# A hybrid attention network on eight cores: masks written by ScalarE, row maxima subtracted by VectorE in the first stack, a new order of instructions, and value pairs copied in 16 transfers

**Profile.** One profiled execution on the slowest core, in us unless ns is written; L12 is line 12 of the kernel. 1 busy time (PEld: TensorE's weight loads), 2 busy tenths in 40 slices (PEclk: granted clock), 3 DMA queues, 4 the chain that ended last, 5 costly groups with the idle time before them and its releaser, 6 DMA issues. The chain is left out here.

```text
span 1021.8 us, 35515 instructions; the slowest of 8 cores (1009.8 to 1021.8 us)
## 1 busy us (share of the span) xinstructions
PE 898.3 (88%) x14679; PEld 679.6 (67%) x14687; DVE 706.3 (69%) x1232; ACT 633.1 (62%) x1195; POOL 636.5 (62%) x544
## 2 busy tenths in 40 slices
PE   6879999999999999998799776799879889799975
PEld 2347887887888888886643223577767777677764
DVE  2679887687888888883117985577658677676741
ACT  3246877677777878775426533467656567567753
POOL 0569786687887787874202763568657677677630
PEclk9899999899999999998599998899989999999996
DMA  5623333334425234432010000334244423523310
GB/s 163 186 68 101 78 92 106 82 88 119 112 50 161 65 90 121 106 106 80 1 62 1 1 1 0 88 73 112 65 104 111 121 64 92 127 56 90 78 46 9
DMA packets 57031, 83.65 MB, mean 82 GB/s; under 512 B 10788, under 2 KB 28072, under 8 KB 56744
## 3 DMA queue, kind: packets, MB, share of 16 engines
q1 hardware_dynamic: 56872, 81.38, 30.4%
HBM read 37.11 MB, written 0.20 MB: 37 GB/s over the span
## 5 line engine op out<-in xcount | busy, mean ns | idle before, releaser
L981 POOL TENSOR_TENSOR qk_rows<-rot_products 128x512 f32<-128x512 f32 x168 | 220.4, 1313 | 73.1 <-DVE rot_products L823 70.6
L823 DVE TENSOR_TENSOR rot_products<-psum,rot_scaled 128x1024 f32<-128x1024 f32 x168 | 205.0, 1220 | 59.7 <-issue 33.2
L989 POOL TENSOR_TENSOR qk_rows<-qk_rows,rnorm 128x512 f32<-128x512 f32 x168 | 173.3, 1057 | 98.4 <-DVE rnorm L850 98.4
L445 PE MATMUL psum<-wqkv_hi,xs_hi 128*128 128x512 f32 x252 | 121.2, 481 | 21.8 <-DVE rot_products L823 12.8
L681 ACT ACTIVATE squares<-psum 128x512 f32<-128x512 f32 x168 | 100.1, 597 | 39.9 <-PE psum L449 37.5
L541 PEld LDWEIGHTS psum<-probs_t,v_pairs 64*64 64x64 f32 x5376 | 95.6, 139 | 44.0 <-issue 42.3
L541 PE MATMUL psum<-probs_t,v_pairs 64*64 64x32 f32 x5376 | 108.9, 225 | 10.2 <-issue 5.2
L830 DVE TENSOR_REDUCE sumsq<-squares 128x8 f32<-128x512 f32 x168 | 111.7, 677 | 1.2
L970 POOL TENSOR_TENSOR probs<-probs,rden 128x512 f32<-128x512 f32 x84 | 95.3, 1144 | 26.3 <-DVE rden L866 25.9
L449 PE MATMUL psum<-wqkv_hi,xs_lo 128*128 128x512 f32 x252 | 102.6, 407 | 0.6 <-POOL xs_lo L963 0.5
L446 PE MATMUL psum<-wqkv_lo,xs_hi 128*128 128x512 f32 x252 | 101.4, 403 | 0.6 <-issue 0.6
(11 more groups left out here) (154 smaller groups left out, 1667.3 us busy)
## 6 DMA issues: line engine op xcount, KB each, us to landing
v_pairs<-v_rows SPq DMA_DIRECT2D x252, 128.0 KB
wqkv_staged<-in_Wqkv SPq DMA_DIRECT2D x36, 512.0 KB, 4.5
v_pairs<-v_rows SPq DMA_DIRECT2D x168, 64.0 KB
wo<-in_Wo SPq DMA_DIRECT2D x12, 512.0 KB, 5.2
w<-in_W SPq DMA_DIRECT2D x12, 341.0 KB, 5.4
w<-in_W SPq DMA_DIRECT2D x12, 128.0 KB
mb_bc_pick<-in_mb_bc_pick SPq DMA_DIRECT2D x1, 1024.0 KB, 4.7
qk_scale<-in_qk_scale SPq DMA_DIRECT2D x1, 768.0 KB, 7.4
```

The source lines that it names most:

```text
L445: PE.matmul(bank_c, xh, hi, start=True, stop=False)
L823: V.tensor_tensor(m["mm"][:, c % 2, :, :].rearrange("p a (h e) -> p a h e", e=DH), ps, cos_sin, ALU.mult)\
L981: G.tensor_tensor(m["qk"][:, s % 2, c * CH:(c + 1) * CH].rearrange(half, a=2, e=DH // 2), cos, sin[:, :, ::-1, :], ALU.add).then_inc(S["ad ...
L989: G.tensor_tensor(part, part, m["rn"][:, s % 2, HC * c:HC * c + HC].unsqueeze(2).to_broadcast([P, HC, DH]), ALU.mult).then_inc(S["rot_done ...
```

**Old kernel.**

| what | value |
|---|---|
| time, median of 3 runs (lowest to highest) | 1025.47 us (1023.18 to 1028.55) |
| the profiled execution | 1023.87 us; span of its slowest core, core 4, 1021.8 us |
| busy share, PE / DVE / ACT / POOL | 88% / 69% / 62% / 62% |
| first stack, about 90 to 510 us | 24 steps |
| Mamba part, about 530 to 665 us | 16 states, scanned by VectorE |
| second stack, about 670 to 1021 us | 18 steps |
| mean granted TensorE clock, cores 0 to 7 | 0.947 to 0.965 |

**Computes.**

```python
qkv = x @ Wqkv;  q, k, v = split(qkv, 3, -1)          # 16 heads of 64
q = rotate(l2norm(q) * qs);  k = rotate(l2norm(k) * ksc)
# windows of 32 queries; each sees its own 32 keys and the 32 before them
bk2, bv2 = look(bk), look(bv)                          # pairs of windows
mask = (it < jb) | (it > jb + w) | (jb == -1)
sim = einsum('bhwie,bhwje->bhwij', bq, bk2) * 8.0
sim = where(mask, -finfo.max, sim)
attn = softmax(sim, -1)
out = einsum('bhwij,bhwje->bhwie', attn, bv2) @ Wo
x = mid = x + out
x = mid + (a * gelu(gate)) @ W2 + b2                   # a, gate from layernorm(mid) @ W1
```

**Modification.**

- ScalarE writes the mask into the score banks (`act_mask`, one activation a step for both banks), in both stacks; the two TensorE products of `pe_mask` are gone.
- In the first stack VectorE adds the negated maxima on the way from the score banks to `probs` (`dve_sub`), and the exp works in place in `probs`; the two TensorE products of `pe_shift` are left only in the second stack.
- The lists of parts of PE, ACT, DVE and POOL are in a new order in both stacks.
- `pe_warm` puts products with zeros (`pe_busy`) ahead of waits in the last step of each stack: 12 + 3 + 5 + 3 + 2 + 9 + 6 of them.
- The value pairs are copied in 16 transfers of 32 partitions a step.
- In the Mamba part the filling products between the real ones are gone, and the product for dt and its copies come ahead of those for z.
- Loads of `Wo` and of the MLP's weights are issued in two parts.

The diff, cut; the orders of ACT, of DVE in the second stack and of POOL are left out.

```diff
@@ -51,7 +51,7 @@
 THIRDS = 3
 WQ = 3 * INNER // THIRDS
 VP_SLOTS = 3
-PAIRS = 16 * 2 * (WPT + 1)
+PAIRS = 16 * 4 * WPT
 RSQ_OPS, NORM_OPS = 4, 5
 MASKED = -1e30
...
@@ -283,6 +283,13 @@
             PE.wait_ge(zeroed, 1)
             for _ in range(products):
                 PE.matmul(into, busy[:, 0:P], busy[:, :], start=True, stop=True)
+
+        def pe_warm(s, products):
+
+            last = STACKS[stack_of(s)][1] - 1
+            if s == last:
+                PE.wait_ge(S["v_ev"], 2 * last + 2)
+                pe_busy(products, bank[0])
...
@@ -486,20 +495,10 @@
                                     m["p"][:, 4 * g + i, :, :].rearrange("p a k -> p (a k)"), ident[:, :])
             last.then_inc(S["pT_mm"], 1)
 
-        def mask_of(s):
-
-            return masks[:, 1 if STEPS[s][1] == 0 else 0, :].unsqueeze(1).to_broadcast([P, HP, 2 * WIN])
-
-        def pe_mask(s):
-
-            for par in range(2):
-                wait(PE, S["exp_done"], s)
-                PE.matmul(s_ps[par], ident_b[:, :], mask_of(s), start=True, stop=False, skip_group_check=True)
-
         def pe_shift(s):
 
             PE.wait_ge(S["max_done"], s + 1)
-            if s == 0:
+            if s == STACKS[1][0]:
                 PE.wait_ge(ident_ready, 1)
             for par in range(2):
                 last = PE.matmul(s_ps[par], ident_r[:, :],
...
@@ -511,6 +510,7 @@
 
             t = STEPS[s][1]
             if half == 0:
+                PE.wait_ge(S["mask"], s + 1)
                 PE.wait_ge(S["qkT_ev"], 4 * s + 4)
             for hp in range(4 * half, 4 * half + 4):
                 for par in range(2):
@@ -529,6 +529,7 @@
 
 
             if q == 0:
+                pe_warm(s, 3)
                 PE.wait_ge(vp_sem[s % VP_SLOTS], vp_count(s))
                 PE.wait_ge(S["pT_ev"], 2 * s + 2)
                 if s > STACKS[stack_of(s)][0]:
...
@@ -589,62 +596,60 @@
             (first, end), on = STACKS[k], steps_of(k)
             if k == 0:
                 for step in range(first - 1, end + 3):
-                    on(step - 3, pe_up)
+                    on(step - 1, pe_qk_t, 0)
+                    on(step - 3, pe_pv, 3)
+                    on(step - 1, pe_qk_t, 1)
+                    on(step - 1, pe_qk_t, 2)
+                    on(step - 3, pe_wo, 0)
+                    on(step - 3, pe_wo, 1)
+                    on(step, pe_proj, 2)
+                    on(step - 1, pe_qk_t, 3)
+                    on(step - 3, pe_center)
+                    on(step, pe_proj, 3)
+                    on(step - 3, pe_var)
                     on(step - 1, pe_scores, 0)
                     on(step, pe_proj, 4)
+                    on(step - 3, pe_gate)
+                    on(step - 3, pe_up)
+                    on(step - 2, pe_probs_t, 0)
+                    on(step - 1, pe_scores, 1)
+                    on(step - 3, pe_down)
                     on(step - 2, pe_probs_t, 1)
-                    on(step - 3, pe_down)
-                    on(step - 1, pe_scores, 1)
+                    on(step, pe_proj, 5)
                     on(step - 2, pe_pv, 0)
-                    on(step, pe_proj, 5)
-                    on(step - 2, pe_pv, 1)
-                    on(step - 1, pe_shift)
-                    on(step - 2, pe_pv, 2)
-                    on(step - 2, pe_pv, 3)
                     on(step + 1, pe_proj, 0)
                     on(step + 1, pe_proj, 1)
-                    on(step - 2, pe_wo, 0)
-                    on(step - 2, pe_wo, 1)
-                    on(step, pe_qk_t, 0)
+                    on(step - 2, pe_pv, 1)
+                    on(step - 2, pe_pv, 2)
+            else:
+                for step in range(first - 1, end + 2):
                     on(step, pe_qk_t, 1)
-                    on(step - 2, pe_center)
+                    on(step - 1, pe_shift)
+                    on(step, pe_proj, 4)
+                    on(step - 2, pe_gate)
+                    on(step - 2, pe_up)
+                    on(step, pe_proj, 5)
+                    on(step, pe_qk_t, 2)
+                    on(step, pe_qk_t, 3)
+                    on(step - 2, pe_down)
+                    on(step - 1, pe_probs_t, 0)
+                    on(step - 1, pe_probs_t, 1)
+                    on(step + 1, pe_proj, 0)
+                    on(step + 1, pe_proj, 1)
+                    on(step - 1, pe_pv, 0)
+                    on(step - 1, pe_pv, 1)
+                    on(step - 1, pe_pv, 2)
                     on(step + 1, pe_proj, 2)
-                    on(step - 2, pe_var)
-                    on(step, pe_qk_t, 2)
+                    on(step - 1, pe_pv, 3)
                     on(step + 1, pe_proj, 3)
-                    on(step, pe_qk_t, 3)
-                    on(step, pe_mask)
-                    on(step - 1, pe_probs_t, 0)
-                    on(step - 2, pe_gate)
-            else:
-                for step in range(first - 0, end + 3):
-                    on(step - 1, pe_qk_t, 1)
-                    on(step - 1, pe_mask)
-                    on(step - 3, pe_gate)
-                    on(step - 3, pe_up)
-                    on(step - 1, pe_proj, 5)
-                    on(step - 1, pe_qk_t, 2)
-                    on(step - 3, pe_down)
-                    on(step - 1, pe_qk_t, 3)
-                    on(step - 2, pe_probs_t, 0)
-                    on(step, pe_proj, 0)
-                    on(step, pe_proj, 1)
-                    on(step - 2, pe_probs_t, 1)
-                    on(step - 1, pe_scores, 0)
-                    on(step - 2, pe_pv, 0)
-                    on(step, pe_proj, 2)
-                    on(step - 2, pe_pv, 1)
-                    on(step, pe_proj, 3)
-                    on(step - 2, pe_pv, 2)
-                    on(step - 2, pe_pv, 3)
-                    on(step - 1, pe_scores, 1)
-                    on(step - 2, pe_wo, 0)
-                    on(step - 2, pe_wo, 1)
-                    on(step - 1, pe_shift)
-                    on(step - 2, pe_center)
-                    on(step, pe_proj, 4)
-                    on(step - 2, pe_var)
-                    on(step, pe_qk_t, 0)
+                    on(step - 1, pe_wo, 0)
+                    on(step, pe_scores, 0)
+                    on(step - 1, pe_wo, 1)
+                    on(step, pe_scores, 1)
+                    on(step - 1, pe_center)
+                    on(step + 1, pe_qk_t, 0)
+                    on(step - 1, pe_var)
...
@@ -697,6 +702,14 @@
             out = m["qt"][:, hp:hp + 4, :] if g < 2 else m["kt"][:, hp:hp + 4, WIN + t * P:WIN + (t + 1) * P]
             A.activation(out, tr_ps[g % 2].rearrange("p (i q) -> p i q", i=4), ACT.Copy).then_inc(S["qkT_ev"], 1)
 
+        def act_mask(s):
+
+            wait(A, S["sub_done"], min(s, STACKS[0][1]))
+            wait(A, S["exp_done"], s)
+            A.activation(psum[:, 4:6, :].rearrange("p a (h k) -> p (a h) k", k=2 * WIN),
+                         masks[:, 1 if STEPS[s][1] == 0 else 0, :].unsqueeze(1).to_broadcast([P, HEADS, 2 * WIN]),
+                         ACT.Copy).then_inc(S["mask"], 1)
+
...
@@ -705,10 +718,15 @@
             A.activation(m["ny"][:, :], m["ny"][:, :], ACT.Exp, scale=-0.5).then_inc(S["rseed"], 1)
 
         def act_exp(s):
-            A.wait_ge(S["shift_mm"], s + 1)
-            wait(A, S["pT_mm"], 2 * s)
-            A.activation(m["p"][:, :, :, :].rearrange("p h a k -> p a h k"),
-                         psum[:, 4:6, :].rearrange("p a (h k) -> p a h k", k=2 * WIN), ACT.Exp).then_inc(S["exp_done"], 1)
+            rows = m["p"][:, :, :, :].rearrange("p h a k -> p a h k")
+            if stack_of(s) == 0:
+                A.wait_ge(S["sub_done"], s + 1)
+                A.activation(m["p"][:, :, :, :], m["p"][:, :, :, :], ACT.Exp).then_inc(S["exp_done"], 1)
+            else:
+                A.wait_ge(S["shift_mm"], s + 1 - STACKS[1][0])
+                wait(A, S["pT_mm"], 2 * s)
+                A.activation(rows, psum[:, 4:6, :].rearrange("p a (h k) -> p a h k", k=2 * WIN), ACT.Exp)\
+                    .then_inc(S["exp_done"], 1)
...
@@ -852,9 +873,18 @@
         def dve_max(s):
 
             V.wait_ge(S["s_mm"], 2 * s + 2)
-            wait(V, S["shift_mm"], s)
+            wait(V, S["shift_mm"], s - STACKS[1][0])
             V.tensor_reduce(m["mx"][:, :, :], psum[:, 4:6, :].rearrange("p g (h k) -> p g h k", k=2 * WIN), AX.X, ALU.max,
                             negate=True).then_inc(S["max_done"], 1)
+
+        def dve_sub(s):
+
+            V.wait_ge(S["max_done"], s + 1)
+            wait(V, S["pT_mm"], 2 * s)
+            V.tensor_tensor(m["p"][:, :, :, :].rearrange("p h a k -> p a h k"),
+                            psum[:, 4:6, :].rearrange("p a (h k) -> p a h k", k=2 * WIN),
+                            m["mx"][:, :, :].bitcast(F32).unsqueeze(3).to_broadcast([P, 2, HP, 2 * WIN]), ALU.add)\
+                .then_inc(S["sub_done"], 1)
...
@@ -907,45 +937,46 @@
         def dve_stack(k):
             (first, end), on = STACKS[k], steps_of(k)
```

(208 more changed lines are left out.)

42 lines of the change are left out of this document (1 added, 41 removed).

**Forecast.** TensorE was taken as the bound where the change acts most (busy 195.0 of 200 us). Terms: -22 - 4 - 4 - 2 = -32, 4 given back: 997 us; no range, but the strongest contrary way ended at about 1040 us.

**Outcome.** Change in run time: -3.2%.

The kernel after the change took 996.07 us (median of 4 runs, 993.8 to 998.79) against 1027.01 us before: a ratio of 0.9684, 95% interval 0.9607 to 0.9761. The sum of the prediction was 997 us. Some executions of any kernel run longer, with a lower granted clock on the cores of one half of the chip: medians are taken over all executions, ratios and intervals without these. The terms of the sum do not stand where the time was saved.

What follows compares the result with a forecast made beforehand.

Steps and rivals of the forecast that it cites:

- The first stack, the prediction's largest term: First stack: mask and shift products leave TensorE, period falls from 17.4 to 16.5 us, 24 x 0.9 = 22 us saved.
- The sixteen copies: Value-pair copies: sixteen take 9.6 us of the queue against 6.0 for ten, inside the period, read a step later: 0.
- The second stack, counted as 4 us for mask and order: Second stack, 18 steps: only the mask goes, about 0.4 us a step; with the order 0.2 counted, 4 us saved.
- the chain from one layer to the next: Second stack, 19.5 us a step: PE busy only 181 of 200 us, so this chain partly limits it.
- Mamba, counted as 2 us for the order: Mamba part: the dt path no longer stands behind z's activations, 2 us saved.
- Longer filling of the deeper pipeline: Filling of the pipeline takes longer as it is deeper: 4 us given back.
- Fillers in the last steps: Drains of both stacks, clock down to 0.59: filling products give back about 2 us each, 4 in all.

**Why the sum was right and its terms were not.**

The change saved about 3% (996.1 us against 1027.0, ratio 0.9684, interval 0.9607 to 0.9761), and the forecast of 997 us held. That the total came out is luck: the first stack gave 19 us less than forecast, the second stack and the Mamba part 17 us more.

**Main cause of the gain.** The second stack gave 18.6 us (394.9 to 376.3), the Mamba part 6.2 (111.4 to 105.2), the first stack 0.8 (451.0 to 450.2), as means of the cores. In the second stack it is the new order of the parts. The other parts of the change that could bear on it were changed by themselves, and the stack stayed near where it was: with its mask alone put back on TensorE it took 375.1 us, without the fillers of the last step 376.5, with ten transfers instead of sixteen 379.0, with the first stack as before and ten transfers 379.9; and with the split of the weight loads alone, on the kernel before, it took 398.1. No run put the old order itself back.

What the new order removed are stops of TensorE: breaks of 0.7 us or more inside a run of like products, with no wait for a semaphore. They were 17.3 us a core before, 2.4 after. Turns with no stop at the full clock take 18.78 us before and 18.77 after; 72 of 136 turns held a stop before, at 20.95 us on the mean, and 15 after. Of the 28 stops of 2.0 us or more before, 25 had half the clock (0.50, 1.2 GHz) in them or within 6 us behind them, and the one of 4.5 us made its turn 25.1 us.

The stops are waits for instructions. All 89 of the trace before and all 33 after, on 8 cores, stand at the same place of a block of 256 of TensorE's instructions, and all end 1.20 to 1.71 us after the end of a packet of the DMA queue that brings instructions. What makes that packet late is argued, not shown. In the longest stop it began 1.7 us after TensorE had stopped, with the DMA engines' share at 0.9 to 1.1, and most stops (58 of 89) stand in the scores, of which 64 products and their loads pass in 0.9 us; but no run held the order and took the other DMA traffic away. The Trainium skill, page "Runtime: NRT & Kernel Launch", section "Instruction fetch mechanics", says that an engine's instructions are refilled in blocks of 16 KiB (256 instructions) over a DMA queue of its own, and that the cost of crossing a block is mostly hidden. The trace agrees with the size (118 packets in 1.93 MB for 30,257 instructions, 118.2 blocks); of the some 46 blocks that a core begins in the second stack, 9.4 stopped it for 0.7 us or more before.

**The first stack, the prediction's largest term (24 steps of 0.9 us, 22 in all): missed in size.** The count of what leaves TensorE was right: mask and shift products took 12.1 us of 200, about 1.06 us a turn. The step that failed is the one from TensorE's freed time to the turn of the loop, which is 17.2 us before and after. It was taken that TensorE's time falls out of the turn as it falls out of TensorE's load, unless another engine's load stands in the way, and VectorE was named. With VectorE's pass of 1.22 us left out altogether the first stack took 451.2 us: not it. With the products put back on TensorE in the new order it took 458.3 us: they are worth 8.1 us there, 0.34 us a step, and the rest of the change had cost this stack 7.3 us (451.0 to 458.3). Where the time went stands in the trace: between gate and down products the new order has less other work, and TensorE waits there 0.47 us a turn where it waited none before, and most other groups of products follow each other at longer intervals, 8.7 us more in 200. That these hand-overs from one part to the next set the turn is a reading of the trace; no run moved a single part. The old lists with their products, copying in ten transfers, did the first stack in 445.9 us and the whole kernel in 998.8 (ratio 0.9688): the first stack's part of the change is worth nothing beside them.

**The sixteen copies, counted as 0: right for the new order, by luck of it.** In the new order 16 or 10 transfers make no difference to the kernel's time (1001.2 us with ten, ratio 0.9687 against 0.9684). In the old order of the first stack 16 cost 26 us (471.9 against 445.9 us): a step's copies hold the queue for 11 to 12 us of a 17.2 us turn, and `v_rows`, which must not be overwritten before it is copied, waited 16.6 to 22.5 us in all for them on each core, and never with ten. The argument that the copies are read a step later looked at the reader only; the writer of the source comes first.

**The second stack, counted as 4 us for mask and order, and 2 for its drain: 18.6.** The mask is worth nothing (375.1 us with it on TensorE, 376.3 without). It was taken that the chain from one layer to the next limits this stack, at 19.5 us a step. What was missed is that its turns were not uniform: 18.8 us undisturbed, 20.0 on the mean. The trace before showed the sign of it, a granted clock of 0.97 between 750 and 950 us, where there is no drain.

**Mamba, counted as 2 us for the order: 6.2.** The order, with dt ahead of z, gives 2.6; the fillers, whose removal was given no price, 3.6: with them back between the real products the stretch took 108.8 us. They stood on TensorE ahead of products that others wait for.

**Longer filling of the deeper pipeline, counted as +4: +5.5**, of which 3.4 are the sixteen transfers (the first stack's filling took 52.0 us with ten, 55.4 with sixteen).

**Fillers in the last steps, counted as 4 us: 0 in the time.** Without them the kernel took 997.4 us (ratio 0.9670). They raised the granted clock of the second drain from 0.84 to 0.94 and more, but the drain took 54.5 us without them and 51.8 to 55.2 with them in eight kernels.

**What to carry to other kernels.**

Check a forecast by stage, between fixed events in both traces: here a total that was right within 1 us hid a first term that was wrong by 21. Work taken off the busiest engine pays only if the order still fills its hand-overs, so price the order as a change of its own. When a transfer is cut into more pieces, look at who may write the source again, not only at who reads the copy; and when the mean turn is longer than the usual one, look for stops inside runs of like instructions before looking for a chain.

**What the hardware showed that was not expected.**

TensorE stopped for 0.7 to 4.5 us inside runs of like products without a semaphore, 9.4 times a core in the second stack before and 2.2 times after. All 122 stops of both traces stand at one place of a block of 256 instructions, and TensorE went on 1.20 to 1.71 us after the block's packet of 16,384 bytes had ended. So in this program the order of the parts, and the number of transfers beside them, changed how often the next instructions came late. Behind the stop of 4.5 us products ran at clock 0.50 for about 6 us.

Cutting copies from 10 to 16 transfers of the same bytes made such stops fewer with the new lists (8.5 and 9.2 us a core in the second stack with ten, 1.4 to 5.4 in seven kernels with sixteen), and the whole kernel no faster.
